# The last graph of two attention layers: odd heads through a second bank, an earlier eighth head, and two steps on VectorE

## The chip, the cores and the metric

The kernel runs on one core of one Trainium2 chip. The metric is the device time of one execution in microseconds. A core has five engines that work in parallel, each through its own queue in order: TensorE (PE, matmuls and transposes), ScalarE (ACT), VectorE (DVE), GpSimd (POOL) and SyncE (SP), which here only issues DMAs. They wait for one another through semaphores. Matmul results land in PSUM, which has eight banks; everything else is in SBUF.

## The reference

A batch of B = 32 graphs of N = 256 nodes with D = 256 features passes four layers. Each is `x = layernorm(x + f(x, adj))`, the normalisation over the features, and all graphs share one adjacency matrix.

- Layer 0, message passing: a degree-weighted projection plus `adj @ (x Wj)`.
- Layers 1 and 3, attention with 8 heads of 32 features: `q, k, v` are projections of x with biases; `scores = q k^T / sqrt(32)`, masked by adj; `attn = softmax(scores)`; `out = concat(attn v) Wo^T + bo`.
- Layer 2, graph attention: one head whose logits are the leaky ReLU of a source term plus a destination term, masked, softmax, times `x W`.

All in float32. Projections are computed in three passes: an operand is split into a high part (rounded to the format fp32r) and a low part (what is left), and high·high, high·low and low·high are summed.

## The kernel before

The layers run one after another over all 32 graphs. Within a layer the work is software-pipelined by graph: each engine has a function `step(g)`, and `run_layers` (one loop per engine) calls it for g = 0 to 31 and some beyond the ends, so that one step holds pieces of several graphs. The middle steps are a hardware loop; the last eight, from B-4 to B+3, are unrolled, so `g.is_number(B - 1)` and the like can pick single ones. `g.has(n)` asks whether graph g+n exists. What an engine does is exactly the written order of its `step`.

The layers overlap at their ends. `OPENED_AFTER` says after which step of a layer each engine runs the first steps (-2 and -1) of the next one; before the first of them it runs `opening`, which holds waits for the old layer. SP has its own table, derived from the same one. For layer 1 both opening steps come behind step B (=32), that is behind everything of graph 31 but its y_sum and normalisation. Step -2 of layer 2 loads x(0) and x(1) (SP), transposes x(0) (PE), and splits it (ACT the high part, DVE the low part). Step -1 does the same for x(1), computes the destination term of graph 0 (`dst_rows`, `masked_max`) and its projection `wh(0)`. x_res, in SBUF, holds the activations of all graphs between layers; a layer's output is stored there by DMA and the next layer's x is loaded from there by DMA into x_in, which has two slots. At step 2 of layer 2 every engine waits for all stores of layer 1 (`ALL_STORED_BEFORE`).

An attention layer treats one graph g in these pieces:

- q, k, v on PE; bank 0 (BANK_X) takes the transposed x, q, v and the transposed reciprocals in turn, bank 2 (BANK_PROJ) takes k and the output projection.
- `scores` in two halves of four heads, DVE's masked maximum per head (`masked_max`, L937), ACT's exponentials per head (`exps`, L859: two instructions of 128x256 and readouts of the sums).
- `transpose_probs(g, h)` (L739) turns head h's probabilities, four 128x128 transposes into bank 3 (BANK_PT). Even heads are then copied to SBUF by DVE (`pt_even`, L947), odd ones by ACT (`pt_odd`, L869). Since all heads use the one bank, each transpose waits for the copy of the head before. T0 to T7 below are these transposes of graph 31.
- `pv(g, 0)` and `pv(g, 1)` (L756) multiply by v for heads 0 to 3 and 4 to 7, the second in the following step.
- The reciprocals of the sums go through POOL (`recip_rows`, L657), PE (`transpose_recip`, L771, into bank 0) and ACT (`recip_t_copy`, L875).
- DVE `normalize_o` (o_t, L958), ACT `o_high` (L881), POOL `o_low` (L665), PE `project_out` (12 matmuls at the helper's L238), DVE `y_sum` (L966) and `dve_stats` (L433, L441), POOL `pool_rstd` (L448, L452) and `pool_normalize` (L460, two instructions of 128x256), then the store.

In step B-1 PE's order is T0, pv(30,1), T1, transposed reciprocals of 30, scores(31,1), T2, T3, T4, pv(31,0), T5, T6, output(30), T7; in step B: pv(31,1), transposed reciprocals of 31, output(31). ACT copies head 7 at the head of step B. In step B POOL does the reciprocals of 31, rstd and normalisation of graph 30 and then the low part of 31; the rstd and normalisation of 31 are in step B+1. DVE's step B is y_sum(30), statistics of 30 and o_t of 31; step B+1 is y_sum(31) and its statistics.

Of the kernel before, what the change touches and what calls it, by code (L numbers as in the profile page):

```python
# [99 lines left out]
OPENED_AFTER = {(0, B - 1): [-2], (0, B): [-1], (1, B): [-2, -1], (2, B - 1): [-2], (2, B): [-1]}  # L100
# [4 lines left out]
def graph_layers_kernel(nc, x, adj, L0_W, L0_b, L1_Wq, L1_bq, L1_Wk, L1_bk, L1_Wv, L1_bv, L1_Wo, L1_bo,  # L105
# [3 lines left out]
    with ctx:  # L109
# [499 lines left out]
        class Attention(Layer):  # L609
# [10 lines left out]
            def __init__(self, L):  # L620
                super().__init__(L, ["q_ps", "k_ps", "v_ps", "q_ready", "k_ready", "v_ready",
                                     "scores_ps", "max_ready", "exp_ready",
                                     "pt_ps",
                                     "pt_even", "pt_odd",
                                     "pv_done",
                                     "recip_ready", "recip_rep_ready", "recip_t_ps", "recip_t_ready",
                                     "o_ready", "o_high", "o_low"])

                def all_used_before(eng, h):

                    if h in (2, 3):
                        eng.wait_ge(layers[L - 1].s["out_ready"], B)
                    elif h == 0:
                        eng.wait_ge(layers[L - 1].s["y_ps"], B)

                self.all_used_before = all_used_before
# [11 lines left out]
            def gpsimd(self, pool):  # L648
# [21 lines left out]
                def step(g):  # L670
                    if g.has(-1):
                        recip_rows(g + -1)
                    if g.has(1):
                        self.pool_residual(pool, g + 1, [bias_o[self.L][:]] * NT)
                    if g.has(-2):
                        self.pool_rstd(pool, g + -2)
                        self.pool_normalize(pool, g + -2)
                    if g.has(-1):
                        o_low(g + -1)
                return step  # L680

            def tensor(self, pe):
# [48 lines left out]
                def transpose_probs(g, h):  # L731
                    pe.wait_ge(S["exp_ready"], g.count(H, h + 1))
                    if h % 2:
                        pe.wait_ge(S["pt_even"], g.count(H // 2, (h + 1) // 2))
                    else:
                        wait(pe, S["pt_odd"], g.count(H // 2, h // 2))
                    for kt in range(NT):
                        for qt in range(NT):
                            last = nc.tensor.transpose(  # L739
                                ps[:, BANK_PT, kt * N + qt * P:kt * N + (qt + 1) * P],  # L740
                                probs[:, h, qt, kt * P:(kt + 1) * P], ident[:])
# [20 lines left out]
                def transpose_recip(g):  # L762

                    pe.wait_ge(S["recip_rep_ready"], g.count(1, 1))
                    if g.has(2):
                        pe.wait_ge(S["q_ready"], g.count(1, 3))
# [23 lines left out]
                def step(g):  # L790
# [33 lines left out]
                    if now:  # L824
                        transpose_probs(g, 6)
                    if before:
                        project_out(g + -1, 0)
                        project_out(g + -1, 1)
                    if now:
# [3 lines left out]
            def scalar(self, act):  # L833
# [30 lines left out]
                def pt_odd(g, h):  # L864
# [4 lines left out]
                    nc.scalar.activation(probs_t[:, h, :], ps[:, BANK_PT, :], ACT.Copy  # L869
# [13 lines left out]
                def step(g):  # L883
# [3 lines left out]
                    if before:  # L887
# [25 lines left out]
                    if now:  # L913
                        exps(g, 7)
                return step

            def vector(self, dve):
# [43 lines left out]

                def y_sum(g):
# [6 lines left out]
                def step(g):  # L969
# [11 lines left out]
                    if g.has(-2):  # L981
                        self.dve_stats(dve, g + -2)
                    if before:
                        normalize_o(g + -1)
                    if now:
# [21 lines left out]
        class GraphAttention(Layer):  # L1007
# [28 lines left out]
            def tensor(self, pe):  # L1036
                S = self.s

                def dst_rows(g):

                    pe.wait_ge(S["xt_high"], g.count(1, 1))
                    pe.wait_ge(S["xt_low"], g.count(1, 1))
                    wait(pe, S["max_ready"], g.count())
# [203 lines left out]
        def opening(eng, L):  # L1247
# [8 lines left out]
            if eng is nc.tensor:  # L1256
                eng.wait_ge(before.s["xt_low"], B)
                for name in {0: ["mi_scaled"], 1: ["recip_t_ready", "o_ready", "v_ready"],
                             2: ["wh_ready", "e_src_ready"]}[L - 1]:
# [54 lines left out]
```

## Time and profile before

| | us |
|---|---|
| median of three runs | 1360.83 (1360.61 to 1361.30) |
| the profiled execution | 1358.77 |
| its span, first to last instruction | 1356.70 |
| PE busy | 1291.9 (95%) |
| ACT busy | 1054.1 (78%) |
| DVE busy | 1039.2 (77%) |
| POOL busy | 587.2 (43%) |

Busy shares are averages over the whole span. Matmuls are pipelined and their modelled lengths overlap, so a 128x256 matmul is shown with 278 ns although the next starts 0.12 us later. The granted clock is a share of full speed (1.00 is 2.4 GHz, 0.50 is 1.2 GHz); its mean over the span is 0.981. Layer 1 ends around 687 us, layer 3 at the end of the span.

### The profile page before, as it was taken

How to read it: one execution, taken by the hardware profiler on the slowest of the kernel's cores; microseconds unless marked ns; L12 is line 12 of the kernel's file. 1: busy time of each engine (PE TensorE's matmuls, PEld its weight loads, DVE VectorE, ACT ScalarE, POOL GpSimd, SP SyncE). 2: the span in 40 equal slices, each digit the busy share in tenths (PEclk: the TensorE clock that was granted, in tenths of full speed). 3: DMA queues.
4: the chain of work that ended last, by engine and by line, in shares of the span. 5: the costliest groups of instructions: out<-in, count | busy, mean ns of one | idle time of the engine just before them, and what ended most of it. 6: DMA issues, size and time to landing. Idle time of an engine off the chain costs nothing.

```text
span 1356.7 us, 39558 instructions
## 1 busy us (share of the span) xinstructions
PE 1291.9 (95%) x11768; PEld 1087.0 (80%) x11768; DVE 1039.2 (77%) x3841; ACT 1054.1 (78%) x3187; POOL 587.2 (43%) x912
## 2 busy tenths in 40 slices
PE   5999989999999999999699998899999999999994
PEld 4888868888888888888589887688888888888883
DVE  5788857777877878787579998587878787777874
ACT  3444458888888888888567877688888888888883
POOL 3556523444454445444323233244445444444544
PEclk8999989999999999999889999899999999999997
DMA  4233310110101010000122222101011001101000
GB/s 144 96 116 113 106 66 25 41 41 31 38 32 39 31 39 37 32 31 25 42 85 105 96 108 88 46 25 41 33 39 39 31 31 39 39 31 39 33 24 24
DMA packets 50744, 71.83 MB, mean 53 GB/s; under 512 B 6000, under 2 KB 26096, under 8 KB 50672
## 3 DMA queue, kind: packets, MB, share of 16 engines
q1 hardware_dynamic: 50672, 70.93, 14.6%
q8 instruction: 37, 0.61, 0.2%
q14 instruction: 35, 0.29, 0.1%
HBM read 12.20 MB, written 8.39 MB: 15 GB/s over the span
## 4 chain that ended last, share of the span: by engine, by line
PE 83%; DVE 8%; issue 4%; ACT 2%; DMA 1%; POOL 1%; DVEq 1%; SPq 0%; POOLq 0%
PE ps L238 37%; PE ps L739 19%; PE ps L726 10%; PE ps L756 9%; PE ps L402 3%; PE ps L771 2%; DVE probs L1160 1%; DVE stats L433 1%; PE ps L1078 1%; DVE probs_t L1217 1%; DVE probs_t L1171 1%; DMA x_res<-in_L_gnn_Wo 0%; ACT probs L859 0%; PE ps L288 0%; DVE mean_var L441 0%
## 5 line engine op out<-in xcount | busy, mean ns | idle before, releaser
L859 ACT ACTIVATE probs<-probs,neg_max 128x256 f32<-128x256 f32 x1024 | 509.4, 502 | 33.5 <-DVE neg_max L937 33.3
L937 DVE CUSTOM_DVE_ANT_0 probs<-ps,mask 128x256 f32<-128x256 f32 x1024 | 367.7, 416 | 11.3 <-PE ps L726 9.3
L739 PE MATMUL ps<-ident,probs 128*128 128x128 f32 x2048 | 323.5, 281 | 12.7 <-DVE probs_t L947 6.6
L739 PEld LDWEIGHTS ps<-ident,probs 128*128 128x128 f32 x2048 | 225.9, 141 | 111.0 <-issue 66.6
L657 POOL TENSOR_SCALAR recip_rep<-recip,defined 128x256 f32<-128x256 f32 x128 | 59.6, 476 | 378.7 <-DVE recip L952 378.7
L869 ACT ACTIVATE probs_t<-ps 128x512 f32<-128x512 f32 x256 | 153.1, 598 | 85.7 <-PE ps L739 85.7
L859 ACT ACTIVATION_READ_ACCUMULATOR probs<-probs,neg_max 128x1 f32 x1024 | 197.2, 193 | 0.0
L947 DVE COPY probs_t<-ps 128x512 f32<-128x512 f32 x256 | 175.5, 686 | 13.4 <-PE ps L739 11.1
L415 DVE TENSOR_TENSOR xt_l<-ps,xt_h 128x512 fp32r<-128x512 f32 x96 | 66.1, 688 | 138.8 <-ACT xt_h L410 138.8
L460 POOL TENSOR_SCALAR y_out<-y_sb,mean_var,rstd 128x256 f32<-128x256 f32 x128 | 155.3, 1218 | 16.6 <-POOL rstd L452 16.6
L448 POOL TENSOR_SCALAR var_eps<-mean_var 128x2 f32<-128x2 f32 x128 | 24.5, 191 | 313.6 <-DVE mean_var L441 313.6
L726 PE MATMUL ps<-k_sb,q_sb 32*128 32x256 f32 x2048 | 149.2, 406 | 4.2 <-DVE probs_t L1217 2.2
L756 PE MATMUL ps<-probs_t,v_sb 128*32 128x256 f32 x2048 | 138.8, 389 | 1.6 <-ACT probs_t L869 1.6
L726 PEld LDWEIGHTS ps<-k_sb,q_sb 32*128 32x128 f32 x2048 | 93.8, 186 | 28.8 <-issue 21.1
L452 POOL TENSOR_TENSOR rstd<-var_eps,minus_half 128x2 f32<-128x2 f32 x128 | 90.8, 710 | 10.8 <-POOL var_eps L448 0.3
L958 DVE TENSOR_TENSOR o_t<-ps,recip_t 128x512 f32<-128x512 f32 x64 | 44.3, 692 | 65.5 <-ACT recip_t L875 46.6
L494 POOL TENSOR_TENSOR x_res<-x_in,bias_o 128x256 f32 (+1 forms) x128 | 91.7, 737 | 0.0
L756 PEld LDWEIGHTS ps<-probs_t,v_sb 128*32 128x32 f32 x2048 | 53.9, 110 | 45.8 <-issue 24.2
L665 POOL TENSOR_TENSOR o_t_l<-o_t,o_t_h 128x512 fp32r<-128x512 f32 x64 | 83.0, 1296 | 8.5 <-ACT o_t_h L881 8.5
L402 PE MATMUL ps<-ident,x_in 128*128 128x128 f32 x512 | 78.5, 277 | 7.2 <-DMA x_in<-x_res 1.7
L937 DVE DVE_READ_ACCUMULATOR2_ANT neg_max<- 128x1 f32 x1024 | 84.9, 83 | 0.0
L410 ACT ACTIVATE xt_h<-ps 128x512 fp32r<-128x512 f32 x96 | 57.1, 594 | 30.5 <-PE ps L402 29.8
(181 smaller groups left out, 3386.7 us busy)
## 6 DMA issues: line engine op xcount, KB each, us to landing
x_res<-y_out SPq DMA_DIRECT2D x96, 256.0 KB, 2.3
x_in<-x_res SPq DMA_DIRECT2D x96, 256.0 KB, 2.3
x_in<-in_x SPq DMA_DIRECT2D x32, 256.0 KB, 2.8
out_y<-y_out SPq DMA_DIRECT2D x32, 256.0 KB, 2.1
x_res<-in_L_gnn_W SPq DMA_DIRECT2D x3, 256.0 KB, 5.0
x_res<-in_L_gnn_Wq SPq DMA_DIRECT2D x2, 256.0 KB, 5.2
x_res<-in_L_gnn_Wk SPq DMA_DIRECT2D x2, 256.0 KB, 5.5
x_res<-in_L_gnn_Wv SPq DMA_DIRECT2D x2, 256.0 KB, 5.7
```

What stands on the lines that cost most here:

```text
L238: last = nc.tensor.matmul(pe_out, st[a], mv[b], start=(i == 0), stop=(i == n - 1))
L402: last = nc.tensor.transpose(ps[:, BANK_X, dt * N + nt * P:dt * N + (nt + 1) * P], x_in[:, g.par, nt * D + dt * P:nt * D + (dt + 1) * P], ...
L452: nc.gpsimd.tensor_tensor(rstd[:], var_eps[:], minus_half[:], ALU.pow).then_inc(self.s["rstd_ready"], 1)
L460: last = nc.gpsimd.tensor_scalar(y_out[:, g.par, nt * D:(nt + 1) * D], self.y(g)[:, nt, :], mean_var[:, nt, 0:1], rstd[:, nt:nt + 1], ALU. ...
L494: last = nc.gpsimd.tensor_tensor(self.x_of(g, slice(nt, nt + 1)), x_in[:, g.par, s], const[nt], ALU.add)
L726: last = nc.tensor.matmul(ps[:, BANK_S + a, qt * N:(qt + 1) * N], q_sb[head, g.par, ot, qt * P:(qt + 1) * P], k_sb[head, g.par, ot, :], st ...
L739: last = nc.tensor.transpose(ps[:, BANK_PT, kt * N + qt * P:kt * N + (qt + 1) * P], probs[:, h, qt, kt * P:(kt + 1) * P], ident[:])
L756: last = nc.tensor.matmul(ps[a * DH:(a + 1) * DH, BANK_O, ot * N:(ot + 1) * N], v_sb[:, g.par, kt, h * DH:(h + 1) * DH], probs_t[:, h, kt ...
L859: last = nc.scalar.activation(probs[:, h, qt, :], probs[:, h, qt, :], ACT.Exp, bias=neg_max[:, g.par, j:j + 1], scale=-1.0, accum_out=sums ...
L869: nc.scalar.activation(probs_t[:, h, :], ps[:, BANK_PT, :], ACT.Copy).then_inc(S["pt_odd"], 1)
L937: last = nc.vector.tensor_tensor_reduce(probs[:, h, qt, :], ps[:, BANK_S + h % HG, qt * N:(qt + 1) * N], mask[:, qt, :], -SCALE, HIGHEST, ...
L947: nc.vector.tensor_copy(probs_t[:, h, :], ps[:, BANK_PT, :]).then_inc(S["pt_even"], 1)
```

## The change

Six edits, all for graph 31 (B-1) of layers 1 and 3 or for the opening of layer 2:

1. T3, T5 and T7 of graph 31 write bank 0 instead of bank 3. T3 waits until the transposed reciprocals of graph 30 have been copied out of it; T5 and T7 for ACT's copy of the odd head before. T4 and T6 wait only for the copy of the even head before.
2. T7 of graph 31 stands ahead of output(30) on PE instead of behind it, and ACT copies head 7 at the end of its step B-1 instead of inside step B.
3. The low part of graph 31's o_t is computed by DVE (`last_o_low`), right behind o_t in its queue.
4. Graph 31's normalisation is done by DVE (`last_normalize`), in step B+1 behind its statistics. rstd stays on POOL, so DVE waits there.
5. Step -2 of layer 2 and `opening` are moved from behind step B to behind step B-1 of layer 1, on every engine. SP's loads of x(0) and x(1) are thereby ahead of the store of graph 30; PE's transpose of x(0) is ahead of pv(31,1), ACT's high part of x(0) ahead of the copy of the reciprocals of 31, DVE's low part ahead of y_sum(30).
6. Waits to go with it: PE's opening waits for all odd copies instead of for the last reciprocals and o_t; the transposed reciprocals of 31 wait for the odd copies and, in layer 1, for the low part of layer 2's x(0), as both use bank 0; `dst_rows(0)` waits for layer 1's last o_t.

```diff
-OPENED_AFTER = {(0, B - 1): [-2], (0, B): [-1], (1, B): [-2, -1], (2, B - 1): [-2], (2, B): [-1]}
+OPENED_AFTER = {(0, B - 1): [-2], (0, B): [-1], (1, B - 1): [-2], (1, B): [-1], (2, B - 1): [-2], (2, B): [-1]}
...
+                def probs_bank(g, h):
+
+                    return BANK_X if g.is_number(B - 1) and h in (3, 5, 7) else BANK_PT
...
                     if g.has(-2):
                         self.pool_rstd(pool, g + -2)
+                    if g.has(-2) and not g.is_number(B + 1):
                         self.pool_normalize(pool, g + -2)
-                    if g.has(-1):
+                    if g.has(-1) and not g.is_number(B):
                         o_low(g + -1)
...
                     pe.wait_ge(S["exp_ready"], g.count(H, h + 1))
-                    if h % 2:
+                    bank = self.probs_bank(g, h)
+                    if bank == BANK_X:
+                        if h == 3:
+                            pe.wait_ge(S["recip_t_ready"], g.count())
+                        pe.wait_ge(S["pt_odd"], g.count(H // 2, h // 2))
+                    elif h % 2:
                         pe.wait_ge(S["pt_even"], g.count(H // 2, (h + 1) // 2))
+                    elif h > 2 and g.is_number(B - 1):
+                        pe.wait_ge(S["pt_even"], g.count(H // 2, h // 2))
                     else:
                         wait(pe, S["pt_odd"], g.count(H // 2, h // 2))
...
                     pe.wait_ge(S["recip_rep_ready"], g.count(1, 1))
+                    if g.is_number(B - 1):
+                        pe.wait_ge(S["pt_odd"], g.count(H // 2, H // 2))
+                        if self.L == 1:
+                            pe.wait_ge(layers[2].s["xt_low"], 1)
...
                         transpose_probs(g, 6)
+                    if g.is_number(B - 1):
+                        transpose_probs(g, 7)
                     if before:
                         project_out(g + -1, 0)
                         project_out(g + -1, 1)
-                    if now:
+                    if now and not g.is_number(B - 1):
                         transpose_probs(g, 7)
...
-                    if before:
+                    if before and not g.is_number(B):
                         pt_odd(g + -1, 7)
...
                         exps(g, 7)
+                    if g.is_number(B - 1):
+                        pt_odd(g, 7)
...
+                def last_o_low(g):
+                    dve.wait_ge(S["o_high"], g.count(1, 1))
+                    nc.vector.tensor_tensor(o_parts[LOW][:].rearrange("p t n -> p (t n)"),
+                                            o_t[:].rearrange("p t n -> p (t n)"),
+                                            o_parts[HIGH][:].bitcast(F32).rearrange("p t n -> p (t n)"),
+                                            ALU.subtract).then_inc(S["o_low"], 1)
+
+                def last_normalize(g):
+                    dve.wait_ge(S["rstd_ready"], g.count(1, 1))
+                    dve.wait_ge(self.stored[g.par], g.turns(16))
+                    part(dve)
+                    for nt in range(NT):
+                        last = nc.vector.tensor_scalar(y_out[:, g.par, nt * D:(nt + 1) * D], y_sb[:, nt, :],
+                                                       mean_var[:, nt, 0:1], rstd[:, nt:nt + 1],
+                                                       ALU.subtract, ALU.mult)
+                    last.then_inc(S["out_ready"], 1)
...
                         self.dve_stats(dve, g + -2)
+                    if g.is_number(B + 1):
+                        last_normalize(g + -2)
                     if before:
                         normalize_o(g + -1)
+                    if g.is_number(B):
+                        last_o_low(g + -1)
...
+                    if g.is_number(0):
+                        pe.wait_ge(layers[1].s["o_ready"], B)
...
-                for name in {0: ["mi_scaled"], 1: ["recip_t_ready", "o_ready", "v_ready"],
-                             2: ["wh_ready", "e_src_ready"]}[L - 1]:
+                if L == 2:
+                    eng.wait_ge(before.s["recip_t_ready"], B - 1)
+                    eng.wait_ge(before.s["pt_odd"], H // 2 * B)
+                for name in {0: ["mi_scaled"], 1: ["v_ready"], 2: ["wh_ready", "e_src_ready"]}[L - 1]:
                     eng.wait_ge(before.s[name], B)
```

## Rows read from the trace of the kernel before

**Rows 1.** The page: share of the span by engine in the chain that ended last.

```profile
PE 83%; DVE 8%; issue 4%; ACT 2%; DMA 1%; POOL 1%; DVEq 1%; SPq 0%; POOLq 0%
```

**Rows 2.** Timeline of graph 31 in layer 3: start us, length us, instruction, [idle before].

```profile
1329.06 0.66 PE L739 MATMUL ps<-ident,probs 128*128 128x128 f32 x4
...
1330.24 0.51 ACT L859 ACTIVATE probs<-probs,neg_max 128x256 f32<-128x256 f32 x1
...
1330.95 0.63 PE L739 MATMUL ps<-ident,probs 128*128 128x128 f32 x4 [1.23 <-DVE probs_t L947]
...
1332.36 0.66 PE L739 MATMUL ps<-ident,probs 128*128 128x128 f32 x4 [0.78 <-ACT probs_t L869]
...
1332.95 1.94 PE L756 MATMUL ps<-probs_t,v_sb 128*32 128x256 f32 x16
...
1338.80 0.69 DVE L966 TENSOR_TENSOR y_sb<-ps,x_res 128x512 f32<-128x512 f32 x1 [0.56 <-PE ps L238]
```

**Rows 3.** Timeline of the end of layer 3, same columns.

```profile
1340.45 0.25 DVE L441 BATCH_NORM_AGGREGATE mean_var<-stats 128x2 f32<-128x6 f32 x2 [0.17 <-DVE stats L433]
...
1342.13 2.42 POOL L460 TENSOR_SCALAR y_out<-y_sb,mean_var,rstd 128x256 f32<-128x256 f32 x2 [0.24 <-POOL rstd L452]
1342.35 0.69 DVE L958 TENSOR_TENSOR o_t<-ps,recip_t 128x512 f32<-128x512 f32 x1 [1.66 <-issue]
1343.08 0.63 ACT L881 ACTIVATE o_t_h<-o_t 128x512 fp32r<-128x512 f32 x1 [0.81 <-DVE o_t L958]
1344.52 1.26 POOL L665 TENSOR_TENSOR o_t_l<-o_t,o_t_h 128x512 fp32r<-128x512 f32 x1
...
1345.88 0.36 PE L238 MATMUL ps<-w3o_h,o_t_h 128*128 128x256 f32 x1 [4.25 <-issue]
...
1348.34 0.69 DVE L966 TENSOR_TENSOR y_sb<-ps,x_res 128x512 f32<-128x512 f32 x1 [5.29 <-PE ps L238]
...
1351.68 2.42 POOL L460 TENSOR_SCALAR y_out<-y_sb,mean_var,rstd 128x256 f32<-128x256 f32 x2 [0.24 <-POOL rstd L452]
```

**Rows 4.** Chain of waits from layer 1 into layer 2: start us, length us, what.

```profile
667.73 1.10 PE ps L756 x16
...
670.11 0.70 DVE o_t L958
...
673.63 2.56 PE ps L238 x12
676.20 0.87 PE ps L402 x4
...
681.23 0.61 DVE y_sb L966
...
684.48 2.44 POOL y_out L460 x2
...
687.48 2.45 DMA x_in<-x_res
...
689.97 0.65 PE ps L402 x4
```

**Rows 5.** Single lines: engine, operation and count, duration ns min/median/max, first and last start.

```profile
L344 DVE TENSOR_SCALAR o_t<-x_res,deg x2: 353/353/353, 21.6 to 22.0; 128x256 f32<-128x256 f32 x2
...
L1206 DVE SCALAR_TENSOR_TENSOR probs<-probs x32: 682/684/762, 686.0 to 841.0; 128x512 f32<-128x512 f32 x32
...
L467 POOL TENSOR_SCALAR neg_mean<-mean_var x31: 191/367/528, 700.6 to 850.2; 128x2 f32<-128x2 f32 x31
```

**Rows 6.** Timeline between layers 1 and 2, SP's queue and DVE, columns as in rows 2.

```profile
659.48 13.34 SPq L394 DMA_DIRECT2D x_res<-y_out  x2
...
686.01 0.76 DVE L1206 SCALAR_TENSOR_TENSOR probs<-probs 128x512 f32<-128x512 f32 x1 [0.58 <-ACT probs L1120]
```

**Rows 7.** Windows: stretch, length, PE busy, PEld, DVE, ACT, POOL, granted clock, DMA share, GB/s.

```profile
660.00:664.00 4.00, 3.66 (x24) 1.73 (x24) 1.23 (x5) 2.11 (x9) 0.69 (x1) 0.57 0.19 70
...
682.00:686.00 4.00, 4.00 (x19) 4.00 (x20) 1.19 (x6) 1.10 (x4) 2.44 (x4) 0.50 0.02 4
```

More of the change, by code:

```diff
@@ L627, in __init__ @@
                                      "o_ready", "o_high", "o_low"])
+                def probs_bank(g, h):
+                    return BANK_X if g.is_number(B - 1) and h in (3, 5, 7) else BANK_PT
+                self.probs_bank = probs_bank
                 def all_used_before(eng, h):
@@ L739, in transpose_probs @@
                             last = nc.tensor.transpose(
-                                ps[:, BANK_PT, kt * N + qt * P:kt * N + (qt + 1) * P],
+                                ps[:, bank, kt * N + qt * P:kt * N + (qt + 1) * P],
                                 probs[:, h, qt, kt * P:(kt + 1) * P], ident[:])
@@ L868, in pt_odd @@
                         self.all_used_before(act, h)
-                    nc.scalar.activation(probs_t[:, h, :], ps[:, BANK_PT, :], ACT.Copy
+                    nc.scalar.activation(probs_t[:, h, :], ps[:, self.probs_bank(g, h), :], ACT.Copy
                                          ).then_inc(S["pt_odd"], 1)
```

## The prediction

> **What bounds the kernel now.** I read the page's engine shares first, then the chain of waits, then the timeline around the two places that the diff touches, then the granted clock there. TensorE (PE) has 95% of the span and the chain is 83% PE [rows 1], so elsewhere the kernel is bound by PE and nothing there is edited. The diff only changes the end of the two attention layers (graph 31, and what follows it). There PE waits: in layer 3 the transposes of graph 31's heads stand with gaps between them [rows 2], and after them stands a string of single steps [rows 3]: o_t by VectorE (DVE) at 1342.35, its high part by ScalarE (ACT) at 1343.08, its low part by GpSimd (POOL) only at 1344.52, the last output on PE at 1345.88, y_sum at 1348.34, normalisation by POOL at 1351.68 for 2.42 us. POOL's low part is late because normalize(30), 2.42 us from 1342.13, stands ahead of it in POOL's queue. Layer 1's end has the same string, and then an opening of layer 2 that hangs on it: transpose of x(0) at 676.20, y_sum(31) 681.23, POOL's normalisation 684.48, store, a load of 2.45 us, and PE's next transpose of x at 689.97 [rows 4]. From there PE is busy without a gap.
>
> **Heads of graph 31 in layer 3, through two banks.** Today each transpose waits for the copy of the head before it, since all share one bank. In the changed kernel T3, T5, T7 write the bank of q, which is free once recip_t(30) is copied. Durations from [rows 2]:
> - T2 ends 1329.06+0.66 = 1329.7, T3 (today 1330.95) follows at once, to 1330.3.
> - T4 then waits only for the exponentials of head 4: they start 1330.24, two ACTIVATEs of 0.50 and a readout, done 1331.3. T4 at 1331.4 (today 1332.36).
> - ACT copies head 3 right behind, 1331.25 to 1331.85, PV(31,0) at 1332.05 (today 1332.95). At full clock it takes the 1.1 us that PV(31,1) takes [rows 4], so it ends 1333.1; T5 to 1333.7.
> - ACT paces the rest: the exponentials of heads 5 and 6 (two of 0.50 a head) end at 1333.8, T6 1333.9 to 1334.55 (DVE copies head 4 beside them), the copy of head 5 takes 0.6 less 0.1 of overlap, the exponentials of head 7 end 1335.3, T7 1335.4 to 1336.05.
> - The output of graph 30 (12 matmuls, 1.41) now comes behind T7: to 1337.45. ACT's copy of head 7 (0.6) lies beside it and is free. Output(30) itself still ends earlier than today (y_sum(30) 1337.5 against 1338.8), so T7 ahead of it costs nothing.
> - PV(31,1) starts 1337.45. In layer 1 today it starts at 667.73 [rows 4], and a step of layer 3 stands 672.24 later (o_t: 1342.35 against 670.11 [rows 3, 4]), thus 1339.97. Gain 2.5.
>
> The sums behind the reciprocals are complete at ACT's end, 1335.3, over 3 us before PE wants the transpose at 1338.5. DVE's statistics of graph 30 (1.9 from y_sum, 1338.80, to the last aggregate, 1340.45+0.25 [rows 2, 3]) end at 1339.4. Both hidden. o_t goes from 1342.35 to 1339.85.
>
> **Low part on VectorE.** High part ends 1339.85+0.73+0.63 = 1341.2. No row shows this subtraction on DVE. Nearest is DVE's leaky step, the same 128x512 with both inputs in SBUF: 682 to 762 ns [rows 5]; I take 0.69. Bounds: 0.4 (half, as the one-input 128x256 of 0.353 would say) to 1.3 (POOL's own). With a hand-over of 0.1 on each side (POOL's end 1345.78 to PE's 1345.88 [rows 3]), the last output starts at 1342.1, today 1345.88: gain 3.8 so far. Nothing waits behind it in DVE's queue, since y_sum(31) needs its result.
>
> **Normalisation on VectorE.** Two instructions of 128x256, one input in SBUF, two scalars per partition. Nearest row: TENSOR_SCALAR of 353 ns [rows 5]; the pair takes 0.63 to 0.7, with or without some overlap of the two; I take 0.63. Bounds 0.5 and 1.4 (two of the 128x512 instruction of 0.69). Against 2.42 that gains 1.8. Layer 3: 3.8 + 1.8 = 5.6 us.
>
> **Layer 1 and the opening of layer 2.** The same start, 672.3 earlier: the output of graph 30 ends at 665.15. Now three things are added or moved.
> - SyncE (SP): the loads of x(0) and x(1) are moved ahead of the store of graph 30, behind that of graph 29, issued 659.48 [rows 6]. They land by 663 with the 2.45 us of a load [rows 4], before they are wanted. The store of 30 (out ready about 672.8) and load(2) (lands 675.7) come behind, and are wanted after 680. Free. Without that cover a late load costs its full lateness.
> - PE transposes x(0) at 665.15 (0.6), ACT splits it (0.6, as its other copies), DVE takes 0.7, with hand-overs to 667.05. Now y_sum(30) and its statistics queue behind that on DVE (1.9): o_t waits to 668.9 instead of 670.11, a gain of 1.2, not 2.5. The new wait of the transposed reciprocals (x's low part) ends 667.2 and is hidden by the same statistics. Output(31) 671.15 against 673.63: 2.5.
> - Output(31) at the half clock that it has today (2.56) ends 673.7. Then only x(1) is transposed (0.87), its low part is done 675.95, layer 2's first maxima run 676.0 to 676.75, y_sum(31) there instead of 681.23: 4.5.
>
> Normalisation adds 1.8: the store is issued at 680.65 instead of 686.93, load(3) lands 683.65. DVE now stands in last_normalize for rstd, and layer 2's source_max(0) with leaky(0) and the negated maxima stand behind it until 680.65; but their input, wh(0), waits for y_sum(31) and ends only at 680 at half clock (676.75+0.61 and 12 matmuls in 2.6). Today wh(0) ends so at 684.5, and x(3) is transposed 5.5 later, of which the maxima, leaky and exponentials take some 3. Behind 680.65 they end 683.7; PE meanwhile has x(2), six and twelve matmuls, some 4 us, to 684.2; with the first probabilities' transpose, x(3) comes at 684.65 against 689.97. Gain 5.3. If the cover of wh(0) is gone (wh at full clock), the hold costs at most 1.3.
>
> **Sum.** 5.6 + 5.3 = 10.9, say 11.0 us. The profiled execution took 1358.77 (span 1356.70, 2.07 around it); it would take 1347.8. The median shown is 1360.83, 2.06 above the profiled run, so I forecast 1349.8.
>
> **Two rules weighed.** DVE's leaky at 686.01 took 0.76 instead of 0.684 while POOL's normalisation ran (684.48 to 686.92 [rows 4]), and did not wait for its end; the other way, POOL's neg_mean has 191 at the least and 367 median in layer 2, where leaky runs beside it [rows 5, 6]. The Trainium skill, page "SBUF — State Buffer", section "SBUF: two separate sides", says that a VectorE instruction with two SBUF inputs and a GpSimd one take a shared port pair as an exclusive lock for a whole instruction. For POOL the trace agrees with a wait to the other's end, for DVE it shows 0.08. By the lock the low part would wait; rival B.
>
> **Rivals.**
> - **A, the half clock stays.** Today PE's granted clock is 0.57 from 660 to 664 [rows 7], after the gaps around T3 and T4, and PV(31,0) takes 1.94 instead of 1.10. The gap ahead of T3 (1.23) goes, one of 1.1 ahead of T4 stays, so it may fall all the same. Then PV takes 0.84 longer on the path and T5 (0.6 at full clock) up to 0.6, 1.4 in each layer: 11.0 - 2.8 = 8.2, 1352.6. The Trainium skill, page "TensorE: Matmul & The Clock Gate", section "What's actually happening", says that the throttled clock is the default and that activity releases it; the rows agree in direction.
> - **B, the lock.** The low part meets normalize(30): in layer 3 its first instruction, begun 1340.8, ends 1342.0, 0.8 late; in layer 1 both begin at 670.3, 1.2 late (one POOL instruction is half of 2.42 [rows 3]). 11.0 - 2.0: 1351.8. Against it stands the leaky of 0.76.
> - **C, layer 2's opening gives its gain back.** PE is at half clock from 682 to 686 though busy all of it [rows 7], 4.00 of 4. If the earlier start leaves it so for 10.6 us longer, 5.3 are lost: 1355.1.
> - **D, slower.** The whole tail of layer 1 now hangs on x(0): PE's transpose stands in its queue ahead of PV(31,1), DVE's and ACT's parts ahead of y_sum(30) and recip_t. One late load stalls it all. It decides from a landing 11 us behind 665.15, thus after 676.2, and at a landing at 680 the time is 1364.7. Against it: SP has nothing to do after 659.48, and a load took 2.45.
> - **E, full clock at both last outputs and wh(0).** 1.1 and 1.0 less there (2.56 and 2.44 against 1.41), and some 0.3 more: gain 13.4, 1347.4.
> - **F, nothing.** ACT's exponentials pace the heads after all and what is won in the tail is lost in the opening: 1360.8.
>
> **How the numbers follow.** Forecast 0.45 (own range 1348.3 to 1351.5, by the bounds of the two moved operations), A 0.20, B 0.10, C 0.10, E 0.07, D 0.04, F 0.04. Range 1347.0 to 1355.0 takes in the forecast, A, B, E and mixtures of A and C, and leaves out D, F and half of C. A measurement of this kernel tells 0.2% (2.7 us) from none. Faster 0.92 (forecast, A, B, C, E), same 0.04, slower 0.04.
>
> **What would show it.** T3 right behind T2, PV(31,1) right behind output(30), each some 2.5 us earlier; the DVE subtraction of 0.69 and output(31) less than 1 us behind the high part; DVE's pair of 0.35 instead of POOL's 2.42, the store 5.6 us earlier from T2 on; in layer 2 transpose x(3) 5.3 us earlier. It is wrong if the clock row of PV(31,0) still says half, if DVE's subtraction stretches to POOL's end, or if PE in layer 2's first three graphs shows new gaps or a longer half clock.

## Result and the profile after

The changed kernel takes 1347.01 us (median of five, 1346.59 to 1347.99), the kernel before beside it 1360.61. The ratio is 0.9909, 95% interval 0.9890 to 0.9929, which is 12.4 us (9.7 to 15.0) faster. The forecast was 1349.8 with a range of 1347.0 to 1355.0: the direction and most of the mechanism hold, and the time lies at the range's very edge; the gain was under-sized by 1.2 us (marks below) to 2.8 us (median against forecast).

The profiled spans are 1356.7 and 1344.7. To see where these 12.0 us came from I count from one mark that both kernels share and that nothing edited touches, the start of ACT's copy of graph 30's transposed reciprocals (recip_t(30); 655.82 and 655.42 in layer 1, 1328.15 and 1321.83 in layer 3).

| us from recip_t(30) | before | after | gain |
|---|---|---|---|
| layer 3: PV(31,1) starts | 11.82 | 9.15 | 2.67 |
| layer 3: last output starts | 17.73 | 13.77 | 3.96 |
| layer 3: end of span | 28.55 | 22.87 | 5.68 |
| layer 1: last output starts | 17.81 | 14.91 | 2.90 |
| layer 1: y_sum(31) starts | 25.32 | 20.41 | 4.91 |
| layer 2: transpose x(3) | 34.15 | 27.48 | 6.67 |
| layer 2: transpose x(4), PE busy since | 38.94 | 32.39 | 6.55 |

6.55 + 5.68 = 12.2. The rest, from x(4) to layer 3's mark, took 633.4 before and 634.0 after; in all fourteen profiles of this study, where it is never edited, it is between 632.2 and 634.7. That, and the scatter of the stretch ahead of layer 1 (its mark lies between 653.4 and 656.8), is why parts are read from the marks and not from whole times below.

The heads of graph 31 in layer 3 after, timeline (start us, us, instruction, [idle before]), against [rows 2]:

```profile
1322.74 1.36 PE L753 MATMUL ps<-ident,probs 128*128 128x128 f32 x8
...
1323.92 0.51 ACT L879 ACTIVATE probs<-probs,neg_max 128x256 f32<-128x256 f32 x1
...
1325.07 0.66 PE L753 MATMUL ps<-ident,probs 128*128 128x128 f32 x4 [0.96 <-ACT probs L879]
...
1325.65 1.07 PE L770 MATMUL ps<-probs_t,v_sb 128*32 128x256 f32 x16
...
1327.52 0.66 PE L753 MATMUL ps<-ident,probs 128*128 128x128 f32 x4 [0.21 <-ACT probs L879]
...
1328.98 0.66 PE L753 MATMUL ps<-ident,probs 128*128 128x128 f32 x4 [0.81 <-ACT probs L879]
...
1330.98 1.07 PE L770 MATMUL ps<-probs_t,v_sb 128*32 128x256 f32 x16
```

T2 and T3 are now one group of eight. T4, T6 and T7 wait for exponentials (`ACT probs L879`) and no longer for copies (`probs_t`), and PV(31,0) has 1.07 instead of 1.94. The end of layer 3, same columns, against [rows 3]:

```profile
1333.36 0.69 DVE L980 TENSOR_TENSOR o_t<-ps,recip_t 128x512 f32<-128x512 f32 x1 [0.37 <-issue]
...
1334.08 0.63 ACT L901 ACTIVATE o_t_h<-o_t 128x512 fp32r<-128x512 f32 x1 [0.81 <-DVE o_t L980]
1334.41 2.43 POOL L460 TENSOR_SCALAR y_out<-y_sb,mean_var,rstd 128x256 f32<-128x256 f32 x2 [0.24 <-POOL rstd L452]
1334.74 0.75 DVE L986 TENSOR_TENSOR o_t_l<-o_t,o_t_h 128x512 fp32r<-128x512 f32 x1 [0.69 <-ACT o_t_h L901]
...
1335.60 0.35 PE L238 MATMUL ps<-w3o_h,o_t_h 128*128 128x256 f32 x1 [2.96 <-ACT o_t_h L901]
...
1338.06 0.69 DVE L1005 TENSOR_TENSOR y_sb<-ps,x_res 128x512 f32<-128x512 f32 x1 [2.57 <-PE ps L238]
...
1341.34 0.73 DVE L996 TENSOR_SCALAR y_out<-y_sb,mean_var,rstd 128x256 f32<-128x256 f32 x2 [1.38 <-POOL rstd L452]
```

From the high part's end to PE's first matmul are 0.89 us, where 2.17 were; POOL's normalisation of graph 30 now runs beside the low part instead of ahead of it. The chain of waits into layer 2 after (start us, us, what), against [rows 4]:

```profile
670.33 2.69 PE ps L238 x12
673.02 0.87 PE ps L402 x4
...
675.91 0.61 DVE y_sb L1005
676.52 0.04 issue
676.57 2.29 PE ps L238 x12
678.86 0.85 PE ps L402 x4
679.72 2.71 PE ps L238 x18
682.42 0.44 PE ps L1113 x4
682.86 0.04 issue
682.90 0.66 PE ps L402 x4
```

Neither normalisation, nor store, nor load is listed any more, but that does not mean that nothing waits for them. PE's weight load (PEld) for the transpose of x(3) still waited for x(3)'s load, if only for 0.27 us:

```profile
682.89 0.42 PEld L402 LDWEIGHTS ps<-ident,x_in 128*128 128x128 f32 x4 [0.27 <-DMA x_in<-x_res]
```

It begins 3.03 us after the issue of layer 1's last store (24.45 from the mark; 27.48 for x(3)). In the kernel before that distance is 3.04 (31.11 and 34.15), and it is 3.03 to 3.05 in ten of the fourteen profiles. So in the changed kernel y_sum(31), the normalisation, the store and the load still set x(3), with PE's own work ending at nearly the same time; x(3) gains 6.67 because y_sum(31) is 4.91 earlier and the way from it to the store 1.75 shorter (4.04 instead of 5.79). The windows (columns as in [rows 7]; the clock is the number behind the POOL column):

```profile
674.00:677.00 3.00, 1.11 (x9) 0.92 (x8) 2.43 (x8) 0.50 (x1) 0.00 (x0) 1.00 0.37 139
677.00:680.00 3.00, 3.00 (x18) 3.00 (x17) 1.41 (x7) 1.07 (x4) 0.92 (x2) 0.57 0.02 5
681.00:685.00 4.00, 3.96 (x33) 3.67 (x33) 3.09 (x12) 3.50 (x12) 0.00 (x0) 1.00 0.57 216
```

Behind y_sum(31) PE stays at the lower level (1.2 GHz) for only some 3 us; before, the clock was 0.50 over 682 to 686 [rows 7].

### The profile page after: what moved, and what is told of

It is laid out like the page before. It is cut to its first block, busy times and chain, and to the rows that moved or that the text cites. A ratio compares the mean times of both kernels' runs of the same rounds, so it can differ in the third digit from the quotient of the medians.

```text
span 1344.7 us, 39558 instructions
## 1 busy us (share of the span) xinstructions
PE 1288.6 (96%) x11768; PEld 1085.5 (81%) x11768; DVE 1041.5 (77%) x3847; ACT 1053.6 (78%) x3187; POOL 580.3 (43%) x906
## 4 chain that ended last, share of the span: by engine, by line
PE 84%; DVE 7%; issue 4%; ACT 2%; DMA 1%; DVEq 1%; POOL 1%; SPq 0%; POOLq 0%; ACTq 0%
PE ps L238 38%; PE ps L753 19%; PE ps L733 10%; PE ps L770 9%; PE ps L402 3%; PE ps L789 2%; PE ps L1123 2%; DVE probs L1205 1%; DVE stats L433 1%; DVE probs_t L1262 1%; ACT probs L879 1%; DVE probs_t L1216 1%; DMA x_res<-in_L_gnn_Wo 0%; PE ps L288 0%; DVE mean_var L441 0%
## 5 line engine op out<-in xcount | busy, mean ns | idle before, releaser
L879 ACT ACTIVATE probs<-probs,neg_max 128x256 f32<-128x256 f32 x1024 | 509.5, 502 | 34.4 <-DVE neg_max L959 34.2
L959 DVE CUSTOM_DVE_ANT_0 probs<-ps,mask 128x256 f32<-128x256 f32 x1024 | 367.9, 416 | 12.4 <-PE ps L733 10.5
L753 PE MATMUL ps<-ident,probs 128*128 128x128 f32 x2048 | 322.8, 280 | 11.9 <-ACT probs L879 6.1
L879 ACT ACTIVATION_READ_ACCUMULATOR probs<-probs,neg_max 128x1 f32 x1024 | 197.3, 193 | 0.0
L460 POOL TENSOR_SCALAR y_out<-y_sb,mean_var,rstd 128x256 f32<-128x256 f32 x124 | 150.8, 1221 | 16.2 <-POOL rstd L452 16.2
```

The source lines that it names most:

```text
L460: last = nc.gpsimd.tensor_scalar(y_out[:, g.par, nt * D:(nt + 1) * D], self.y(g)[:, nt, :], mean_var[:, nt, 0:1], rstd[:, nt:nt + 1], ALU. ...
L753: last = nc.tensor.transpose(ps[:, bank, kt * N + qt * P:kt * N + (qt + 1) * P], probs[:, h, qt, kt * P:(kt + 1) * P], ident[:])
L879: last = nc.scalar.activation(probs[:, h, qt, :], probs[:, h, qt, :], ACT.Exp, bias=neg_max[:, g.par, j:j + 1], scale=-1.0, accum_out=sums ...
L959: last = nc.vector.tensor_tensor_reduce(probs[:, h, qt, :], ps[:, BANK_S + h % HG, qt * N:(qt + 1) * N], mask[:, qt, :], -SCALE, HIGHEST, ...
```

## Experiments

All marks in us from recip_t(30), as above; medians with the ratio to the kernel before on the same chip.

| kernel | L1 last output | y_sum(31) | x(4) | L3 last output | end | median | ratio (95%) |
|---|---|---|---|---|---|---|---|
| before | 17.81 | 25.32 | 38.94 | 17.73 | 28.55 | 1360.61 | 1 |
| changed | 14.91 | 20.41 | 32.39 | 13.77 | 22.87 | 1347.01 | 0.9909 (0.9890 to 0.9929) |
| changed, again | 14.91 | 20.27 | 32.28 | 13.77 | 23.34 | 1346.47 | 0.9894 (0.9873 to 0.9915) |
| heads alone | 16.33 | 23.80 | 37.42 | 16.34 | 27.66 | 1357.59 | 0.9976 (0.9962 to 0.9990) |
| one bank | 17.73 | 23.02 | 34.88 | 15.02 | 23.96 | 1352.65 | 0.9939 (0.9919 to 0.9958) |
| T7 last | 14.91 | 19.75 | 32.85 | 13.55 | 21.83 | 1346.16 | 0.9885 (0.9855 to 0.9915) |
| low part on POOL | 18.00 | 23.71 | 35.72 | 16.33 | 25.88 | 1354.00 | 0.9944 (0.9923 to 0.9965) |
| normalisation on POOL | 14.92 | 19.84 | 35.01 | 13.77 | 23.88 | 1350.13 | 0.9912 (0.9880 to 0.9944) |
| late opening | 13.76 | 24.01 | 36.49 | 13.76 | 22.42 | 1351.25 | 0.9930 (0.9905 to 0.9955) |
| early loads | 13.77 | 19.96 | 31.96 | 13.77 | 22.02 | 1346.93 | 0.9898 (0.9871 to 0.9926) |
| late, filled | 13.76 | 23.83 | 36.31 | 13.76 | 22.13 | 1350.58 | 0.9932 (0.9906 to 0.9958) |
| before, filled | 16.37 | 24.91 | 38.55 | 16.38 | 27.67 | 1358.35 | 0.9972 (0.9956 to 0.9987) |
| changed, filled | 14.92 | 18.97 | 30.97 | 13.77 | 22.12 | 1345.58 | 0.9879 (0.9850 to 0.9909) |
| filled and halved | 14.91 | 19.78 | 31.06 | 13.79 | 22.13 | 1345.56 | 0.9884 (0.9863 to 0.9906) |

(In the last row y_sum(31) is its second half.)

**Changed, again.** 

> The changed kernel once more, on the chip and beside the runs of before that the two others of this set share. Counted from ACT's copy of graph 30's transposed reciprocals the steps of layer 1 come where they did (last output 14.9, y_sum(31) 19.7 to 20.4, transpose x(4) 32.0 to 32.9) and layer 3 ends at 21.8 to 22.9; what varies is the stretch of half clock, up to 1 us at each end, and the rest of the kernel, about 1 us. Ratio 0.988 to 0.993.

The marks came where expected but for layer 3's end, 23.34 where at most 22.9 was expected: there all of the last output was at half clock (2.94 instead of 2.46).

**Heads alone.** The kernel before with edits 1 and 2.

```diff
+                    return BANK_X if g.is_number(B - 1) and h in (3, 5, 7) else BANK_PT
...
+                    if g.is_number(B - 1):
+                        transpose_probs(g, 7)
```

> The kernel before with edits 1 and 2 alone (odd heads through the bank of q, T7 ahead of the output of graph 30); low part and normalisation on POOL, late opening. My account: o_t of graph 31 comes 2.5 us earlier, but the low part waits for POOL's normalisation of graph 30, which moves only with y_sum(30), 1.4 earlier. Last output and everything behind it 1.3 to 1.5 us earlier in each layer, total 2.8 below the kernel before (2 to 4 with the clock). Rival (the heads give what the sum put to them, 2.5 in each layer): 5 below.

o_t(31) came 2.67 earlier, the last output only 1.4, as my account said. The heads pay in full only together with edit 3. By the medians on this chip the gain is 2.3 us, by the marks 2.4, and 2.8 was expected.

**One bank.** The changed kernel with a single bank and T7 behind the output.

```diff
-                    return BANK_X if g.is_number(B - 1) and h in (3, 5, 7) else BANK_PT
+                    return BANK_PT
```

> The changed kernel with edits 1 and 2 taken back on PE: all heads of graph 31 through one bank, T7 behind the output of graph 30 (ACT's copy of head 7 stays at the end of its step B-1). My account: each transpose waits for the copy before it again, PE's granted clock falls to half around PV(31,0), which takes 1.94 instead of 1.07, and PV(31,1) starts 2.5 to 2.7 us later in each layer: in layer 3 at 11.8 instead of 9.15 from the copy of the reciprocals of graph 30, end of the span at 25.5 instead of 22.9. Total 5 us above the changed kernel (4 to 6). Rival (the heads are hidden behind the exponentials anyway, the gain is all from the low part and the normalisation): within 1 us of the changed kernel.

Layer 1 did as expected (2.8 later), layer 3 lost only 1.25; x(4) and the end together are 3.6 later, where 4 to 6 was expected. In the timeline of this kernel, layer 1 first, layer 3 second:

```profile
661.29 1.94 PE L768 MATMUL ps<-probs_t,v_sb 128*32 128x256 f32 x16
...
1329.60 1.07 PE L768 MATMUL ps<-probs_t,v_sb 128*32 128x256 f32 x16
```

The same order of work met half clock in one layer and full clock in the other. So the 2.7 us of the heads are two things, 1.3 from the second bank and 1.4 from the clock; the next run separates them.

**Before, filled.** Work that computes nothing is put into PE's waits.

```diff
+                    if g.is_number(B - 1) and h in (2, 3):
+                        if h == 2:
+                            pe.wait_ge(S["recip_t_ready"], g.count())
+                        for i in range({2: 8, 3: 6}[h]):
+                            nc.tensor.transpose(ps[:, BANK_X, 0:P], ident[:], ident[:])
```

> The kernel before, with 8 transposes of the identity into the unused bank 0 behind T2 of graph 31 and 6 behind T3; they fill PE's waits ahead of T3 and T4 and compute nothing that is used. Theory that idle time there makes the clock fall: the granted clock stays full, PV(31,0) takes 1.07 instead of 1.94 and T5 0.6 instead of 1.1, total 2.6 us below the kernel before, from the clock alone. Rival (the clock falls for another reason, or this kind of work doesn't count): PV(31,0) stays at 1.94 and the total within 0.5 us, or later if the filling delays T3.

```profile
661.57 1.07 PE L761 MATMUL ps<-probs_t,v_sb 128*32 128x256 f32 x16
```

PV(31,0) took 1.07 in both layers and PV(31,1) started at 10.46 instead of 11.9, so 1.4 earlier from the clock alone. With the waits filled the clock stayed full in two places of two; with them empty it was at half in three of four, the fourth being layer 3 of *one bank*, with the same waits of 1.23 and 0.78. So idle waits in front of it do not decide the clock alone; filling them kept it up in both places. It did not add up to 2.6 at the ends (0.4 at x(4), 0.9 at the end), since the half clock now fell over the whole last output of layer 3, and in layer 1 it is given back in the opening.

**T7 last.**

```diff
-                    if g.is_number(B - 1):
-                        transpose_probs(g, 7)
```

> The changed kernel with T7 behind the output of graph 30 again on PE, nothing else taken back. My account: the exponentials of head 7 end just as PE would have done that output, T7 and ACT's copy follow, and PV(31,1) starts within 0.3 us of where it is (9.15 in layer 3); y_sum(30) comes 0.8 to 1.4 earlier, which nothing waits for. Within 0.5 us of the changed kernel in total. Rival (the order matters as the sum had it, copy of head 7 beside the output): 1.0 us later in each layer.

PV(31,1) started at 8.99 in layer 3 and 9.59 in layer 1 (9.15 and 9.58 in the changed kernel). The order of T7 brings nothing: in layer 3 the last output even starts 0.2 earlier with T7 last (13.55 against 13.77). The lower end, 21.83, comes mostly from a last output at full clock.

**Low part on POOL.** `o_low` in POOL's step again, `last_o_low` out.

```diff
-                    if g.has(-1) and not g.is_number(B):
+                    if g.has(-1):
                         o_low(g + -1)
...
-                    if g.is_number(B):
-                        last_o_low(g + -1)
```

> The changed kernel with the low part of graph 31 back on POOL, behind its normalisation of graph 30. My account: in layer 3 POOL is busy with that normalisation until 2.4 us behind 12.6 (from the copy of the reciprocals of graph 30), then 1.3 of its own, so the last output starts at 16.4 instead of 13.8; in layer 1 at 18.0 instead of 14.9. Together 5 to 6 us above the changed kernel; half of the gain of the heads is then lost as well, as POOL's queue, not PE, sets the start. Rival (only the instruction's own length counts, 1.3 against 0.7): 1.2 us in both layers together.

18.0 and 16.3, as expected to 0.1: 3.1 and 2.6 us later. With what hangs on them it is 6.3 by the marks, a little above the 5 to 6 expected. Its POOL queue in layer 3:

```profile
1338.60 2.42 POOL L460 TENSOR_SCALAR y_out<-y_sb,mean_var,rstd 128x256 f32<-128x256 f32 x2 [0.24 <-POOL rstd L452]
1340.99 1.26 POOL L671 TENSOR_TENSOR o_t_l<-o_t,o_t_h 128x512 fp32r<-128x512 f32 x1
```

The larger part is the queue, not the instruction (1.26 against 0.69 to 0.75). Not run was the low part on POOL ahead of its normalisation of graph 30; by these rows it would keep most of the gain (an estimate: 0.5 us lost per layer to the longer instruction).

**Normalisation on POOL.** `pool_normalize` for graph 31 again, `last_normalize` out.

> The changed kernel with the normalisation of graph 31 back on POOL (2.42 us instead of 0.74). My account: 1.7 us later in layer 3 (end at 24.6 instead of 22.9 from the copy of the reciprocals of graph 30) and 1.7 later for the store in layer 1, total 3 to 3.4 above the changed kernel. Rival (layer 2's opening doesn't wait for that store, other work hides it; and DVE, no longer standing in the wait for rstd, does layer 2's maxima earlier): only layer 3's 1.7.

From y_sum(31) to the end of layer 3 are 8.41 us instead of 6.64, and to the issue of layer 1's store 5.80 instead of 4.04: 1.8 each, as the sum had it. Layer 2's opening does wait for that store, and the rival falls:

```profile
682.11 0.66 PE L402 MATMUL ps<-ident,x_in 128*128 128x128 f32 x4 [2.35 <-DMA x_in<-x_res]
```

x(3) is only 1.2 later, as y_sum(31) happened to come 0.6 earlier in this profile. x(4) is 2.6 later, because PE ran at half clock behind that wait; this 1.4 is the clock, not the normalisation. The ratio (0.9912) does not tell this kernel from the changed one (0.9909), each taken against its own runs of the kernel before; the reading rests on the marks.

**Late opening.** Edit 5 taken back.

```diff
-OPENED_AFTER = {..., (1, B - 1): [-2], (1, B): [-1], ...}
+OPENED_AFTER = {..., (1, B): [-2, -1], ...}
...
-                        if self.L == 1:
-                            pe.wait_ge(layers[2].s["xt_low"], 1)
```

> The changed kernel with edit 5 taken back: opening and first step of layer 2 come behind step B of layer 1 again, with the waits of before. Counted from ACT's copy of the transposed reciprocals of graph 30. My account of the change: layer 1's last output then starts as early as layer 3's (13.8 us; the changed kernel has 14.9, the kernel before 17.8), since nothing of x(0) stands between; but x(0)'s transpose and both its splits come behind that output. y_sum(31) some 21.3 (20.4 in the changed kernel, 25.3 before), transpose x(3) 28.5 to 29.5 (27.5 and 34.2). So edit 5 is worth about 1 us and the total is 1.0 us above the changed kernel, 11 below the kernel before. Rival: edit 5 is what carries layer 1's gain (its chain of transposes was what PE waited for); then transpose x(3) comes at 31 or later and the total is 4 or more above the changed kernel. Layer 3 is as in the changed kernel in both.

Here my account failed: x(3) came at 31.39 and x(4) at 36.49, 4.1 later, as its rival said. The chain of waits shows why:

```profile
667.71 2.44 POOL y_out L460 x2
670.14 0.02 issue
670.16 0.49 SPq L394
...
670.82 2.33 DMA x_in<-x_res
673.14 0.14 issue
673.28 1.10 PE ps L402 x4
```

With the tail shortened, PE is done with the last output and waits 2.07 us for x(0), whose load stands in SP's queue behind the store of graph 30, which waits for POOL's normalisation.

**Early loads.** The late opening, but SP's table alone as in the change.

```diff
+TRANSFERS_OPENED_AFTER = {**OPENED_AFTER, (1, B - 1): [-2], (1, B): [-1], (2, B): [], (2, B + 1): [-1]}
```

> The kernel with the late opening, but with SyncE's loads of x(0) and x(1) ahead of the store of graph 30, as the change has them; all other engines open layer 2 late. In the late opening PE waited 2.07 us for the load of x(0) behind layer 1's last output. Theory 1 (the loads' place in SyncE's queue is half of what edit 5 brings, the chain x(0) to x(1) the other half): transpose x(0) at 16.2 to 16.4 from the copy of graph 30's reciprocals instead of 18.15, transpose x(4) at 34.2 to 34.8 instead of 36.5 (the changed kernel 32.4). Theory 2 (what counts is that x(0) is transposed and split before the tail): x(4) stays at 36 or later. Theory 3 (the loads alone are all of edit 5): 32.4 to 33.

x(0) was transposed at 15.3 and x(4) came at 31.96, level with the changed kernel (32.28 and 32.39):

```profile
669.66 0.60 PE L402 MATMUL ps<-ident,x_in 128*128 128x128 f32 x4
```

That is theory 3's outcome, but not quite at equal terms: the last output ran at full clock in this profile and mostly at half clock in the changed kernel. Where both have full clock there, the kernel with PE, ACT and DVE opening early too is 1.0 ahead (*changed, filled*, 30.97). Their early opening costs 1.15 us on the last output (14.92 against 13.77) and gives 2.1 back behind it, as x(0) is done by then. So the place of two loads in SP's queue is most of what edit 5 brings, and the early opening of the other engines some 1 us of it, each from single profiles. By the medians the two cannot be told apart.

**Late, filled.** The late opening with 26 filling transposes ahead of the last output and 22 behind it.

> The late opening once more, SyncE's loads late too, with the granted clock held up: 26 transposes of the identity in PE's wait ahead of the last output of both layers, and 22 behind layer 1's last output, in the wait for the load of x(0). It separates two causes of the late opening's 4.1 us (transpose x(4) at 36.5 from the copy of graph 30's reciprocals, against 32.4 in the changed kernel): half clock from 668 to 682 us, and the load of x(0) behind the store of graph 30. If the load's place sets it: transpose x(0) stays at 18.1 although the last output is done at 15.3, and x(4) comes at 34.8 (2.9 behind the kernel with early loads, 31.96, which had full clock there). If it was the clock: x(4) at 32 to 33.

The last output was at full clock, and so was all up to x(1); y_sum(31) still came at 23.83 and x(4) at 36.31. So the clock ahead of x(0) is not the cause. x(0) was later than expected, as its load took 3.24 us this time:

```profile
672.37 3.24 DMA x_in<-x_res
```

x(4) is 1.5 later than the 34.8 expected. 0.9 of that is this load; and PE, idle again ahead of wh(0), fell back to half clock (columns as in [rows 7]):

```profile
680.00:684.00 4.00, 2.75 (x13) 2.75 (x13) 2.42 (x10) 0.00 (x0) 0.92 (x2) 0.50 0.00 0
```

What the load's place costs is therefore read best at x(0), 2.9 us (18.15 against 15.27); what follows up to x(4) is in part the clock.

**Changed, filled.**

```diff
                     last.then_inc(S["recip_t_ps"], 1)
+                    if g.is_number(B - 1):
+                        for i in range(26):
+                            nc.tensor.transpose(ps[:, BANK_PT, 0:P], ident[:], ident[:])
```

> The changed kernel with 26 transposes of the identity into bank 3, which is free there, behind the transposed reciprocals of graph 31; they fill PE's 3 us of waiting ahead of the last output and compute nothing that is used. This is the prediction's rival E made to happen. If idle time makes the clock fall: the last output takes 1.42 instead of 2.44 in layer 3 and 2.69 in layer 1, total 2 to 3 us below the changed kernel. Rival (the clock falls anyway, or the gain is given back in layer 2's opening, which waits for DVE and POOL): 0 to 1 us, layer 3's alone. If the filling outlasts the wait, the last output starts up to 0.3 us later.

The last output took full clock in both layers, y_sum(31) came at 18.97 and 15.47 instead of 20.41 and 16.23, x(4) 1.4 and the end 0.75 earlier: 2.2 us by the marks, 1.4 by the medians, whose intervals overlap. In the three kernels with this filling the last output took full clock in all six places; without it, in four of twenty-two.

**Filled and halved.** Also the last output's second half into bank 3, and DVE's sum and statistics half by half.

> The changed kernel with 26 transposes of the identity in PE's wait ahead of the last output of both attention layers, and with that output taken half by half: its second half goes to bank 3, so that DVE adds and takes the statistics of the first 128 nodes while PE computes the others. By the filling 1.4 us in layer 1 and 0.75 in layer 3 as measured with it alone; by the halves the sum (0.69 to 0.35) and one bn_stats (0.4) leave the path, some 0.7 in each layer, less a hand-over. Total 3 us below the changed kernel. Rival: in layer 1 PE's own work in layer 2's opening sets the time from y_sum(31) on, so halves give only layer 3's 0.7, total 2.5.

Some 0.7 us in each layer was expected. The halves gave 0.2 us before the normalisation in layer 3, nothing in layer 1 (0.2 later) and 0 at the ends. In layer 3 the first half's sum could not start early:

```profile
1335.49 0.42 DVE L1019 TENSOR_TENSOR y_sb<-ps,x_res 128x256 f32<-128x256 f32 x1 [1.44 <-POOL y_out L460]
```

It waited for POOL's normalisation of graph 30, which still reads y_sb. That is what stands next in this tail. This kernel and *changed, filled* are the fastest here, 0.9 to 1.5 us below the changed kernel by medians, which the intervals do not separate.

## Why the prediction was right, and where it missed

- **Heads.** 2.5 forecast, 2.67 measured, on the path that was worked out: ACT's exponentials set the pace, T7 at the end. Of the gain, 1.4 is the clock and 1.3 the bank; the order of T7, which the working also had, brought none of it. Rival A (half clock stays) did not happen in any of the eleven profiles with two banks.
- **Low part.** 3.8 forecast for the last output of layer 3, 3.96 measured; the instruction 0.69 and 0.75 for a forecast of 0.69.
- **Normalisation.** 1.8 forecast. The instruction is 0.41 each, a pair 0.73 to 0.74, where I took 0.63 from the nearest row of 353 ns [rows 5]: 0.1 too little.
- **Layer 3.** 5.6 forecast, 5.68 measured.
- **Layer 1 and the opening of layer 2**, the step that missed: 5.3 forecast at x(3), 6.67 measured there and 6.55 at x(4). y_sum(31) was 0.4 earlier than worked out (4.91 against 4.5), because o_t(31) followed graph 30's statistics at 12.73 where I had 13.1. The larger part is PE's own work, which the forecast made the bound at x(3), a full us behind the load's landing. It was not: wh(0) began at full clock (0.28 a matmul until 677.3) and took 2.29 instead of 2.6, and "some 4 us" for x(2), six and twelve matmuls, was 0.85 + 2.71 = 3.6, as the granted clock rose inside them, between 680 and 681. I had carried the half clock of the kernel before over into a stretch where PE did other work at other times. PE was then free some 0.3 us ahead of the load, and x(3) took the load's whole gain, 4.91 + 1.75.
- **The total.** 1347.01 is nearer to rival E's 1347.4 than to the forecast, but not by E's way. It also lies below my own range of 1348.3 to 1351.5. That range does not come out of the bounds that I named either: low part 0.4 to 1.3 around 0.69 and normalisation 0.5 to 1.4 around 0.63, in two layers, give 1349.0 to 1352.6. No bound stood for the clock in layer 2's opening, which made the difference.
- **"Free" for the loads.** Right that they cost nothing. But the text credited edit 5's gain to the transposes moved, and did not see that with the tail shortened the late load would have become the bound: without edit 5, 4.1 of the 6.55 us were lost (a part of that by the clock), and moving the loads alone brought them back. A stall that the change removes has to be followed to the next one in every order, also for the edit that one thinks is only cover.
- **Rival B (the lock).** It did not delay DVE: in layer 3 its low part began 0.33 behind POOL's instruction and took 0.75. In layer 1 DVE began first, and POOL paid:

```profile
669.53 0.69 DVE L986 TENSOR_TENSOR o_t_l<-o_t,o_t_h 128x512 fp32r<-128x512 f32 x1 [0.69 <-ACT o_t_h L901]
669.66 2.87 POOL L460 TENSOR_SCALAR y_out<-y_sb,mean_var,rstd 128x256 f32<-128x256 f32 x2 [0.24 <-POOL rstd L452]
```

2.87 instead of 2.42: POOL lost 0.45 us, about the 0.56 for which DVE was still at work; the same 2.87 or 2.88 stands in layer 1 of seven profiles. For DVE behind POOL there is 0.06 here, 0.08 in [rows 5, 6], and nothing in layer 3 of *T7 last*, where DVE's subtraction ran wholly beside POOL's instructions:

```profile
1330.91 2.43 POOL L460 TENSOR_SCALAR y_out<-y_sb,mean_var,rstd 128x256 f32<-128x256 f32 x2 [0.24 <-POOL rstd L452]
1332.53 0.69 DVE L984 TENSOR_TENSOR o_t_l<-o_t,o_t_h 128x512 fp32r<-128x512 f32 x1 [0.70 <-ACT o_t_h L899]
```

The Trainium skill, page "SBUF — State Buffer", section "SBUF: two separate sides", says that whichever of the two starts first holds the shared ports for its whole instruction and the other blocks. For POOL behind DVE the trace agrees nearly (0.45 of 0.56); for DVE behind POOL it does not, and there the measurement decides.
- **Rivals C, D, F** did not occur: the half clock in the opening became shorter, the loads were issued at 659.74, and the marks show no part given back. **E** was not seen in the profile of the changed kernel; in three variants (*T7 last*, *normalisation on POOL*, *early loads*) layer 3's last output ran at full clock by itself (1.7 from its start to y_sum instead of 2.46), and the filling brought it in both layers.

What stays open: the marks give 12.2 us, the ratio 12.4, the medians 13.6. The unchanged stretches scatter by 2.5 and 3.4 us over the profiles, more than this difference, and no run here explains that scatter. Nor does one show why the same waits are followed by half clock in one place and by full clock in another.

## What to carry to other kernels

When a pipeline's end is a string of single steps on several engines, look at which queue each step stands in: a step on a slow engine costs its place in that queue more than its length (on POOL, 2.0 of the 2.6 us in layer 3). When such a tail is shortened, ask at once which DMA is issued behind something in it, and issue it ahead; here two loads ahead of one store were worth most of what moving a whole step on every engine brought. And when a load no longer stands in the listed chain, look at the waits of the instruction that reads it: 0.27 us was left here, and every us won ahead of it still counted. Do not carry a granted clock over from the old trace into a stretch whose work moves: give it as a range of its own.

## What the runs showed of the hardware

- In the kernel before, PE's granted clock fell to half around PV(31,0), with PE idle for 1.23 and 0.78 us ahead of it, and it stayed full in both layers when 14 transposes of the identity filled these waits. With 26 ahead of the last output it was full there in six places of six (four of twenty-two without). Work that computes nothing kept it up.
- The same order of instructions with the same waits met half clock in one layer and full clock in the other (*one bank*: 1.94 and 1.07 for the same 16 matmuls), so a single profile can show 1.4 us that the next does not.
- A 256 KB load from SBUF to SBUF took 2.33 us in one profile and 3.24 in another at the same place.
- A VectorE subtraction with two SBUF inputs held back a GpSimd instruction that was due behind it by 0.45 us in layer 1 of seven profiles. Begun inside a GpSimd instruction it took 0.69 to 0.76 where 0.69 is its time alone, so it did not wait for that instruction's end.
